# Output projection, its base and the layer norm statistics regrouped in a transformer block with a ternary feed-forward part

## The chip, the cores and the metric

The program runs on all 8 cores of one Trainium2 chip. Each core computes 256 of the 2048 tokens (half of one sequence) and needs nothing from another core. The time is that of the slowest core, in microseconds of the device, for one execution. The median of three executions of the kernel before is 111.66 us.

## The reference

The input x has 4 sequences of 512 tokens of width 128. Two blocks follow each other, both with the plain layer norm LN (epsilon 1e-5, no scale) before them and after them:

```python
x = x + LN(attention_block(LN(x)))
x = x + LN(ffn(LN(x)))

# attention_block(x): 16 heads of 64, keys and queries from scaled layer norms of x
p = softmax(q @ k.T / sqrt(128) + mask)          # the mask hits the last key of the first query
h = (p @ v) @ Wo + bo + x                        # x here is LN(input)
y = LN(h) * lnm_s + lnm_b
return gelu_tanh(y @ W1 + b1) @ W2 + b2 + h

# ffn(x): ternary weights, scales per output
h = silu((x @ w1.T) * w1_s) * ((x @ w2.T) * w2_s)
h = gelu((h @ h1.T) * h1_s);  h = gelu((h @ h2.T) * h2_s)
return (h @ w3.T) * w3_s
```

## The kernel before, in words

A core holds its 256 own tokens as two tiles of 128 partitions (QT = 2) and all 512 tokens of its sequence as keys and values. The 16 heads are worked through as 8 pairs. A loop over the pairs computes keys, queries, scores, their maxima, the shifted scores, the exponentials on ScalarE, and the products with the values; the float16 probabilities are kept as a high part (phi) and a low part (plo, made on GpSimd, for the last pairs partly on VectorE). There is no planner: every engine has its instructions in the order in which the code is written, and waits on semaphores.

The end of the attention is written out by hand in TensorE's program. `project(pairs)` (line 403) adds two products for each pair into the PSUM bank PROJECT: the pair's attention output, turned so that its features lie on the partitions (`attT`), against the pair's part of Wo. Each pair's part of attT is made in four steps: values on TensorE, reciprocal and scaling on VectorE (`normalise`, lines 836 and 840, releases `norm_made`), two transposes on TensorE (`turn_att`, line 392), and a scale and bias on VectorE (`attention_out`, line 846, releases `att_made`). The values of the last pair (`last_values`, lines 381 to 383) come in two halves: the first waits for GpSimd's last plo, the second for VectorE's (line 863). VectorE also makes xb, the layer norm of x plus bo (lines 921 and 924).

Behind the projection TensorE issues 13 products whose result nobody reads (`keep_warm`, line 420), while VectorE adds xb to the projection into SBUF (line 957) and starts the layer norm of h. `norm` is one helper for all four layer norms from there on (names h, a, x, o):

```python
for t in range(QT):
    ins = dve.bn_stats(tstat[k][:, t, :], src[:, t, :])          # line 930
done(ins)
for t in range(QT):
    ins = dve.bn_aggr(tmv[k][:, t, :], tstat[k][:, t, :])        # line 933
done(ins)
dve.tensor_scalar(trv[k][:], tmv[k][:, :, 1], EPS, None, ALU.add).then_inc(asked[k], 1)   # line 935
```

GpSimd then takes the power -0.5 (line 753, releases `rooted`), and VectorE scales (line 945), or scales and adds (line 948; there it has centred its source while GpSimd worked, line 940). `done` makes VectorE wait for its own result. After y come two transposes (line 410, into the bank TURN, which is the same bank as PROJECT), six transposes of the identity (line 416), the small MLP, the block's norm a, norm x, 18 more unread products beside those, the feed-forward part and the norm o. GpSimd adds b2 to h (line 757); TensorE adds that sum to the MLP's output by identity products (line 492). VectorE looks at the low halves of the ternary weights (lines 859 and 962); TensorE reads one number from it (line 501) and branches on it.

Of the kernel before, what the change touches and what calls it, by code (L numbers as in the profile page):

```python
# [18 lines left out]
P = 128  # L19
CORES = 8  # L20
B, S, D = 4, 512, 128
# [20 lines left out]
START_PRODUCTS, FILL_PRODUCTS, NORM_PRODUCTS, TWO_NORMS_PRODUCTS = 19, 6, 13, 18  # L42
# [45 lines left out]
TURN = PROJECT = KQ  # L88


def build(nc, a, out):
    with ExitStack() as stack:
# [3 lines left out]
        def sem(name):  # L96
# [51 lines left out]
        hid, blk = (zv[:].rearrange("p (n t d) -> p n t d", n=2, t=QT)[:, n] for n in range(2))  # L148
# [12 lines left out]
        tstat, tmv = ({k: tensor(f"{n}_{k}", [P, QT, w]) for k in NORMS} for n, w in (("tstat", 6), ("tmv", 2)))  # L161
# [8 lines left out]
                 "wfh_made xb_made steps h_out h_made hb2_made y_made y_turned yT_made m1_out m1_made m2_out lo_sized lo_turned lo_known a_made "  # L170
# [43 lines left out]
        with nc.Block() as block:  # L214
# [17 lines left out]
            def _(pe):  # L232
# [173 lines left out]

                def turn(src, ready, done):
# [66 lines left out]
                project(range(2))  # L474
# [3 lines left out]
                project(range(2, 4))  # L478
                turn_att(LAST)
                project(range(4, PAIRS)).then_inc(s["h_out"], 1)  # L480
# [232 lines left out]
            def _(pool):  # L713
                pool.memset(half[:], -0.5).then_inc(s["half_set"], 1)
                for u in range(2):
                    pool.memset(neg[u][:].bitcast(F32), 0.0).then_inc(s["neg_zeroed"], 1)
# [34 lines left out]
                def root(k):  # L751
                    pool.wait_ge(asked[k], 1)
                    pool.tensor_tensor(tr[k][:], trv[k][:], half[:].to_broadcast([P, QT]), ALU.pow).then_inc(rooted[k], 1)

                root("h")
                pool.wait_ge(s["y_made"], 1)
                pool.tensor_tensor(hb2[:], hid[:], row("b2").unsqueeze(1).to_broadcast([P, QT, D]), ALU.add)\
                    .then_inc(s["hb2_made"], 1)
# [13 lines left out]
            def _(dve):  # L772
# [154 lines left out]
                def norm(k, src, dst, plus=None, centred=None, meanwhile=None, made=None):  # L927

                    for t in range(QT):
                        ins = dve.bn_stats(tstat[k][:, t, :], src[:, t, :])  # L930
# [3 lines left out]
                    done(ins)  # L934
                    dve.tensor_scalar(trv[k][:], tmv[k][:, :, 1], EPS, None, ALU.add).then_inc(asked[k], 1)
# [19 lines left out]
                dve.wait_ge(s["xb_made"], 1)  # L955
                dve.wait_ge(s["h_out"], 1)
                dve.tensor_tensor(hid[:], ps[:, PROJECT, 0:QT * D].rearrange("p (t d) -> p t d", t=QT), xb[:], ALU.add).then_inc(s["h_made"], 1)
                dve.wait_ge(s["h_made"], 1)
                norm("h", hid, y).then_inc(s["y_made"], 1)
                low_halves(0)  # L960
# [102 lines left out]
```

## Time and profile before

| | |
|---|---|
| three executions, median (lowest to highest) | 111.66 us (111.20 to 112.02) |
| the profiled execution | 111.02 us |
| its span, slowest core (core 1) | 109.2 us (all cores 107.9 to 109.2) |
| TensorE matmul / weight load busy | 93.6 us (86%) / 72.3 us (66%) |
| VectorE busy | 80.1 us (73%) |
| ScalarE busy | 67.5 us (62%) |
| GpSimd busy | 50.4 us (46%) |
| chain that ended last | PE 57%, DVE 17%, POOL 7%, issue 6%, ACT 6%, DMA 4% |
| mean granted TensorE clock, by core | 0.978 to 0.990 |

PE is TensorE's matmul, PEld its weight load, DVE VectorE, ACT ScalarE, POOL GpSimd, SP SyncE. The span runs from the first to the last instruction of the core; the profiled execution's time is 1.8 us above it. A float32 product that isn't a transpose leaves two records in the trace; a transpose, or a product of 16 bit numbers, leaves one. A row "x8" stands for eight records; its duration runs from the start of the first to the end of the last, and records overlap.

### The profile page before, as it was taken

Reading aid. Unit: us, or ns where it says so; the run is one execution under the profiler, and the core shown is the slowest. Engines: PE = TensorE matmul, PEld = TensorE weight load, DVE = VectorE, ACT = ScalarE, POOL = GpSimd, SP = SyncE. Lnnn points to the kernel's source line nnn. Section 1 sums busy time; section 2 is a strip of 40 time slices with the busy share of each in tenths; the row PEclk is TensorE's granted clock in tenths of the full one; section 3 lists DMA queues with packets and bytes.
Section 4 is the critical chain, followed back from the end, with each engine's and each line's share of the span. In section 5 each row is a group of like instructions: output and inputs, shape, how many; then the busy total and the mean of one; then the engine's idle time right before and its main releaser. Section 6 shows DMA issues by size and latency. Waiting matters only on the chain.

```text
span 109.2 us, 2509 instructions; the slowest of 8 cores (107.9 to 109.2 us)
## 1 busy us (share of the span) xinstructions
PE 93.6 (86%) x1004; PEld 72.3 (66%) x1004; DVE 80.1 (73%) x174; ACT 67.5 (62%) x95; POOL 50.4 (46%) x48
## 2 busy tenths in 40 slices
PE   0299979799798999999999899988999979899910
PEld 0298433446567788796978789868758438699810
DVE  0355669889859698997979998796465844955962
ACT  4033965474899779595978868998017916752300
POOL 3145896000098938768383867240050222832520
PEclk9999999999999999999999999999999999999995
DMA  1998999850000000000000000000000000000001
GB/s 40 251 275 240 309 341 284 206 177 6 0 0 0 9 0 0 6 3 0 6 0 0 6 0 6 0 0 6 0 0 0 0 0 0 0 6 0 3 6 48
DMA packets 3180, 6.10 MB, mean 56 GB/s; under 512 B 352, under 2 KB 1120, under 8 KB 3168
## 3 DMA queue, kind: packets, MB, share of 16 engines
q1 hardware_dynamic: 2880, 5.77, 18.0%
q10 hardware_dynamic: 288, 0.16, 0.6%
q8 instruction: 9, 0.15, 0.6%
q14 instruction: 3, 0.02, 0.1%
HBM read 5.80 MB, written 0.13 MB: 54 GB/s over the span
## 4 chain that ended last, share of the span: by engine, by line
PE 57%; DVE 17%; POOL 7%; issue 6%; ACT 6%; DMA 4%; POOLq 1%; DVEq 0%; ACTq 0%
PE ps L340 10%; PE ps L235 6%; PE ps L416 5%; PE ps L300 5%; PE ps L281 4%; POOL plo L744 4%; DMA given<-in_given 4%; PE ps L362 3%; PE ps L326 3%; PE ps L363 3%; PE ps L364 3%; PE ps L509 2%; DVE neg L824 2%; PE ps L515 2%; DVE p L987 2%
## 5 line engine op out<-in xcount | busy, mean ns | idle before, releaser
L744 POOL TENSOR_TENSOR plo<-p,phi 128x1024 f16<-128x1024 f32 x14 | 30.0, 2144 | 24.3 <-ACT phi L634 22.1
L824 DVE TENSOR_REDUCE neg<-ps 128x2 fp32r<-128x1024 f32 x16 | 19.6, 1225 | 3.8 <-PE ps L303 3.6
L626 ACT ACTIVATE p<-ps 128x1024 f32<-128x1024 f32 x16 | 16.2, 1020 | 6.8 <-PE ps L340 6.8
L634 ACT ACTIVATE phi<-p 128x1024 f16<-128x1024 f32 x15 | 15.8, 1057 | 1.1
L362 PE MATMUL ps<-val,phi 128*128 128x65 f16 x112 | 11.7, 193 | 0.5 <-POOL plo L744 0.3
L363 PE MATMUL ps<-val,phi 128*128 128x64 f16 x112 | 11.7, 194 | 0.0
L364 PE MATMUL ps<-val,plo 128*128 128x65 f16 x112 | 11.6, 192 | 0.0
L362 PEld LDWEIGHTS ps<-val,phi 128*128 128x128 f16 x112 | 10.3, 96 | 1.1 <-issue 0.8
L363 PEld LDWEIGHTS ps<-val,phi 128*128 128x128 f16 x112 | 10.3, 97 | 0.1
L364 PEld LDWEIGHTS ps<-val,plo 128*128 128x128 f16 x112 | 10.3, 98 | 0.0
L416 PE MATMUL ps<-given 128*128 128x128 f32 x31 | 6.0, 365 | 4.8 <-DMA given<-in_given 4.8
L340 PE MATMUL ps<-qh,kh 64*128 64x256 f32 x64 | 9.8, 304 | 0.0
L340 PE MATMUL ps<-qh,kl 64*128 64x256 f32 x64 | 9.0, 278 | 0.0
L340 PE MATMUL ps<-ql,kh 64*128 64x256 f32 x64 | 9.0, 277 | 0.0
L281 PE MATMUL ps<-wv,zv 128*128 128x512 f32 x16 | 8.2, 615 | 0.8 <-DVE v_scales L871 0.8
L416 PEld LDWEIGHTS ps<-given 128*128 128x128 f32 x31 | 5.3, 194 | 4.8 <-DMA given<-in_given 4.8
L641 ACT ACTIVATE val<-ps,v_scales 128x512 f16<-128x512 f32 x8 | 5.5, 687 | 4.3 <-PE ps L281 4.0
L300 PE MATMUL ps<-kh,qh 64*128 64x512 f32 x32 | 7.9, 488 | 0.3 <-DVE wqk L846 0.3
L859 DVE TENSOR_REDUCE low_max<-wf 128x1 f32<-128x512 uint16 (+1 forms) x9 | 7.1, 795 | 0.0
L420 PE MATMUL ps<-phi 128*128 128x512 f16 x31 | 7.0, 379 | 0.0
L852 DVE SCALAR_TENSOR_TENSOR val<-ps,v_scales,val 128x512 f16<-128x512 f32 x8 | 5.9, 746 | 1.5 <-ACT val L641 1.4
L340 PEld LDWEIGHTS ps<-qh,kh 64*128 64x128 f32 x64 | 6.0, 185 | 1.1
(170 smaller groups left out, 233.5 us busy)
## 6 DMA issues: line engine op xcount, KB each, us to landing
wf<-in_wf SPq DMA_DIRECT2D x11, 256.0 KB, 9.7
wqk<-in_wk SPq DMA_DIRECT2D x1, 512.0 KB, 5.9
wqk<-in_wq SPq DMA_DIRECT2D x1, 512.0 KB, 7.2
wv<-in_wv SPq DMA_DIRECT2D x1, 512.0 KB, 8.2
wo<-in_wo SPq DMA_DIRECT2D x1, 512.0 KB, 13.2
x<-in_x SPq DMA_DIRECT2D x1, 256.0 KB, 3.9
rows<-in_rows SPq DMA_DIRECT2D x1, 192.0 KB, 9.6
w1m<-in_w1m SPq DMA_DIRECT2D x1, 128.0 KB, 12.0
```

The lines of the kernel that those rows point to most:

```text
L281: pe.matmul(ps[:, value_bank(n), :], zv[:, tile(n // 2)], wv[:, n % 2 * 512:n % 2 * 512 + 512], start=True, stop=True).then_inc(s["v_out"], 1)
L300: ins = pe.matmul(ps[:, SC + h, :], qh[u][HALF[h], tile(t)], kh[u][HALF[h], :], start=True, stop=t > 0)
L340: ins = pe.matmul(ps[:, ST + 2 * g + h, t * OWN_TOKENS:(t + 1) * OWN_TOKENS], w[HALF[h], at], m[HALF[h], :], start=False, stop=(t, n) == ( ...
L362: pe.matmul(dst, ph, v[:, 0:V1], start=t == 0, stop=False)
L363: pe.matmul(dst[:, 0:HD], ph, v[:, V_LO:VW], start=False, stop=False)
L364: ins = pe.matmul(dst, pl, v[:, 0:V1], start=False, stop=t == KT - 1)
L416: pe.transpose(ps[:, WARM, 0:P], ident[:], ident[:])
L626: act.activation(p32[g][:].rearrange("p h t n -> p (h t n)"), ps[:, ST + 2 * g:ST + 2 * g + 2, :].rearrange("p b n -> p (b n)"), ACT.Exp, ...
L634: act.activation(phi[j % 2][:, g].rearrange("p h t n -> p (h t n)"), p32[g][:].rearrange("p h t n -> p (h t n)"), ACT.Copy).then_inc(s["ph ...
L744: pool.tensor_tensor(plo[j % 2][:, g], p32[g][:], phi[j % 2][:, g], ALU.subtract).then_inc(s["plo_pool"], 1)
L824: dve.tensor_reduce(neg[j % 2][:, t, :].rearrange("p (h w) -> p h w", h=2)[:, :, 0], ps[:, SC:SC + 2, :], AX, ALU.max, negate=True).then_i ...
L859: return dve.tensor_reduce(low_max[:, n:n + 1], wf[:, first:end, :].bitcast(U16)[:, :, ::2], AXY, ALU.max)
```

## The change

Four things change. TensorE issues the projection of pairs 0 to 3 before the last values (it was 0 and 1), that of 4 and 5 after the transposes of pair 6, and that of 6 and 7 at the end (it was 4 to 7). The base xb is added into the same bank by two identity products (`add_base`) instead of by VectorE's add, so h stays in PSUM, and its statistics, its scaling and the sum with b2, now on VectorE, read it there; the transposes of y and z2 go to the bank PV instead. One of the 13 unread products goes. In all four norms the epsilon is no longer added by an instruction: `tstat` has nine columns, of which GpSimd sets the last three once at the start to (0, 0, EPS * D), a third group of count 0 that raises the aggregated variance by EPS, and the aggregate itself asks for the root.

```diff
-START_PRODUCTS, FILL_PRODUCTS, NORM_PRODUCTS, TWO_NORMS_PRODUCTS = 19, 6, 13, 18
+START_PRODUCTS, FILL_PRODUCTS, NORM_PRODUCTS, TWO_NORMS_PRODUCTS = 19, 6, 12, 18
...
-TURN = PROJECT = KQ
+TURN, PROJECT = PV, KQ
...
-        tstat, tmv = ({k: tensor(f"{n}_{k}", [P, QT, w]) for k in NORMS} for n, w in (("tstat", 6), ("tmv", 2)))
+        tstat, tmv = ({k: tensor(f"{n}_{k}", [P, QT, w]) for k in NORMS} for n, w in (("tstat", 9), ("tmv", 2)))
...
+                def add_base():
+
+                    pe.wait_ge(s["xb_made"], 1)
+                    for t in range(QT):
+                        pe.matmul(ps[:, PROJECT, tile(t)], ident[:], xb[:, t, :], start=False, stop=False)
...
                 pe.wait_ge(s["wo_in"], 16)
-                project(range(2))
+                project(range(4))
                 last_values(0)
                 last_values(1)
                 turn_att(LAST - 1)
-                project(range(2, 4))
+                add_base()
+                project(range(4, 6))
                 turn_att(LAST)
-                project(range(4, PAIRS)).then_inc(s["h_out"], 1)
+                project(range(6, PAIRS)).then_inc(s["h_out"], 1)
...
                 pool.memset(half[:], -0.5).then_inc(s["half_set"], 1)
+                for k in NORMS:
+                    pool.memset(tstat[k][:, :, 6:8], 0.0)
+                    pool.memset(tstat[k][:, :, 8:9], EPS * D)
...
                 def root(k):
                     pool.wait_ge(asked[k], 1)
-                    pool.tensor_tensor(tr[k][:], trv[k][:], half[:].to_broadcast([P, QT]), ALU.pow).then_inc(rooted[k], 1)
+                    pool.tensor_tensor(tr[k][:], tmv[k][:, :, 1], half[:].to_broadcast([P, QT]), ALU.pow).then_inc(rooted[k], 1)
 
                 root("h")
-                pool.wait_ge(s["y_made"], 1)
-                pool.tensor_tensor(hb2[:], hid[:], row("b2").unsqueeze(1).to_broadcast([P, QT, D]), ALU.add)\
-                    .then_inc(s["hb2_made"], 1)
...
                     for t in range(QT):
-                        ins = dve.bn_stats(tstat[k][:, t, :], src[:, t, :])
+                        ins = dve.bn_stats(tstat[k][:, t, 0:6], src[:, t, :])
                     done(ins)
                     for t in range(QT):
                         ins = dve.bn_aggr(tmv[k][:, t, :], tstat[k][:, t, :])
-                    done(ins)
-                    dve.tensor_scalar(trv[k][:], tmv[k][:, :, 1], EPS, None, ALU.add).then_inc(asked[k], 1)
+                    ins.then_inc(asked[k], 1)
+                    dve.wait_ge(asked[k], 1)
...
-                dve.wait_ge(s["xb_made"], 1)
                 dve.wait_ge(s["h_out"], 1)
-                dve.tensor_tensor(hid[:], ps[:, PROJECT, 0:QT * D].rearrange("p (t d) -> p t d", t=QT), xb[:], ALU.add).then_inc(s["h_made"], 1)
-                dve.wait_ge(s["h_made"], 1)
+                hid = ps[:, PROJECT, 0:QT * D].rearrange("p (t d) -> p t d", t=QT)
                 norm("h", hid, y).then_inc(s["y_made"], 1)
+                dve.tensor_tensor(hb2[:], hid, row("b2").unsqueeze(1).to_broadcast([P, QT, D]), ALU.add).then_inc(s["hb2_made"], 1)
```

How the instructions stand on TensorE in front of the last values (L381 to L383), in the kernel before and then in the changed one (given holds the identity, wqk is the memory of attT):

```order
L363 MATMUL ps<-val,phi 128x64
L364 MATMUL ps<-val,plo 128x65
L403 MATMUL ps<-wo,wqk 128x128 x4
L381 MATMUL ps<-val,phi 128x65
L382 MATMUL ps<-val,phi 128x64
```

```order
L363 MATMUL ps<-val,phi 128x64
L364 MATMUL ps<-val,plo 128x65
L403 MATMUL ps<-wo,wqk 128x128 x8
L381 MATMUL ps<-val,phi 128x65
L382 MATMUL ps<-val,phi 128x64
```

Four projection products, those of pairs 2 and 3, have moved ahead of the last values.

On TensorE from the end of the last values to the transposes of y, in the kernel before and then in the changed one (L392 are the transposes of pair 6 and then of pair 7, L420 and L426 the unread products):

```order
L383 MATMUL ps<-val,plo 128x65
L392 MATMUL ps<-given,att 128x128 x2
L403 MATMUL ps<-wo,wqk 128x128 x4
L392 MATMUL ps<-given,att 128x128 x2
L403 MATMUL ps<-wo,wqk 128x128 x8
L420 MATMUL ps<-phi 128x512 x13
L410 MATMUL ps<-given,z 128x128 x2
```

```order
L383 MATMUL ps<-val,plo 128x65
L392 MATMUL ps<-given,att 128x128 x2
L411 MATMUL ps<-xb,given 128x128 x2
L403 MATMUL ps<-wo,wqk 128x128 x4
L392 MATMUL ps<-given,att 128x128 x2
L403 MATMUL ps<-wo,wqk 128x128 x4
L426 MATMUL ps<-phi 128x512 x12
L416 MATMUL ps<-given,z 128x128 x2
```

Two base products have come in between the two pairs of transposes, and the block behind the second pair has four products where it had eight.

On VectorE from the last attention output to the weights' maxima, before and then in the changed kernel (zv is the memory of h, z that of y, hb the sum with b2):

```order
L846 TENSOR_SCALAR wqk<-ps,v_scales,given 128x256
L957 TENSOR_TENSOR zv<-ps,xb 128x256
L930 BN_STATS tstat_h<-zv 128x6 x2
L933 BN_AGGR tmv_h<-tstat_h 128x2 x2
L935 TENSOR_SCALAR trv_h<-tmv_h 128x2
L945 TENSOR_SCALAR z<-zv,tmv_h,tr_h 128x128 x2
L859 TENSOR_REDUCE low_max<-wf 128x1 x2
```

```order
L853 TENSOR_SCALAR wqk<-ps,v_scales,given 128x256
L937 BN_STATS tstat_h<-ps 128x6 x2
L940 BN_AGGR tmv_h<-tstat_h 128x2 x2
L952 TENSOR_SCALAR z<-ps,tmv_h,tr_h 128x128 x2
L965 TENSOR_TENSOR hb<-ps,rows 128x256
L866 TENSOR_REDUCE low_max<-wf 128x1 x2
```

The add and the epsilon's instruction have gone, and the sum with b2 has come in behind the scaling.

## Rows read from the trace of the kernel before

**Rows 1.** page, part 2: TensorE's granted clock, tenths, in 40 slices of the span

```profile
PEclk9999999999999999999999999999999999999995
```

**Rows 2.** timeline, PE, attention tail: start us, us, what, count, [idle before <-releaser]

```profile
70.95 1.14 PE L403 MATMUL ps<-wo,wqk 128*128 128x128 f32 x8
...
72.42 0.20 PE L381 MATMUL ps<-val,phi 128*128 128x65 f16 x1 [0.34 <-POOL plo L744]
...
73.50 0.20 PE L381 MATMUL ps<-val,phi 128*128 128x65 f16 x1 [0.18 <-DVE plo L863]
...
74.24 0.41 PE L392 MATMUL ps<-given,att 128*128 128x128 f32 x2
...
74.49 1.06 PE L403 MATMUL ps<-wo,wqk 128*128 128x128 f32 x8
...
75.84 0.44 PE L392 MATMUL ps<-given,att 128*128 128x128 f32 x2 [0.29 <-DVE att L840]
...
76.12 1.95 PE L403 MATMUL ps<-wo,wqk 128*128 128x128 f32 x16
```

**Rows 3.** timeline, DVE, the end of the same stretch

```profile
76.32 0.54 DVE L846 TENSOR_SCALAR wqk<-ps,v_scales,given 128x256 f32<-128x256 f32 x1 [0.53 <-PE ps L392]
```

**Rows 4.** timeline, all engines, the normalisation of h

```profile
77.90 2.97 PE L420 MATMUL ps<-phi 128*128 128x512 f16 x13
...
78.17 0.42 DVE L957 TENSOR_TENSOR zv<-ps,xb 128x256 f32<-128x256 f32 x1 [1.31 <-PE ps L403]
...
78.63 0.49 DVE L930 BATCH_NORM_STATS2 tstat_h<-zv 128x6 f32<-128x128 f32 x2
...
79.15 0.25 DVE L933 BATCH_NORM_AGGREGATE tmv_h<-tstat_h 128x2 f32<-128x6 f32 x2
...
79.44 0.17 DVE L935 TENSOR_SCALAR trv_h<-tmv_h 128x2 f32<-128x2 f32 x1
...
79.69 0.70 POOL L753 TENSOR_TENSOR tr_h<-trv_h,half 128x2 f32<-128x2 f32 x1 [7.32 <-DVE trv_h L935]
...
80.42 0.60 DVE L945 TENSOR_SCALAR z<-zv,tmv_h,tr_h 128x128 f32<-128x128 f32 x2 [0.82 <-POOL tr_h L753]
...
81.08 0.44 PE L410 MATMUL ps<-given,z 128*128 128x128 f32 x2 [0.21 <-DVE z L945]
```

**Rows 5.** timeline, all engines, the other three normalisations

```profile
83.31 0.16 DVE L962 TENSOR_REDUCE lo_size<-low_max 128x1 f32<-128x9 f32 x1
...
84.68 0.49 DVE L930 BATCH_NORM_STATS2 tstat_a<-ps 128x6 f32<-128x128 f32 x2 [1.20 <-PE ps L496]
...
86.55 0.61 DVE L948 SCALAR_TENSOR_TENSOR x<-zv,tr_a,x 128x128 f32<-128x128 f32 x2 [0.19 <-POOL tr_a L753]
...
89.64 0.44 PE L410 MATMUL ps<-given,z 128*128 128x128 f32 x2 [0.70 <-DVE z L945]
...
106.60 0.61 DVE L948 SCALAR_TENSOR_TENSOR res<-z,tr_o,x 128x128 f32<-128x128 f32 x2 [0.50 <-POOL tr_o L753]
```

**Rows 6.** lines by form, DVE, 68 to 110 us: busy us, mean ns of one | idle

```profile
L846 DVE TENSOR_SCALAR wqk<-ps,v_scales,given 128x256 f32<-128x256 f32 x3 | 1.6, 544 | 1.1 <-PE ps L392 1.1
...
L945 DVE TENSOR_SCALAR z<-zv,tmv_h,tr_h 128x128 f32<-128x128 f32 x2 | 0.6, 344 | 0.8 <-POOL tr_h L753 0.8
...
L940 DVE TENSOR_SCALAR zv<-ps,tmv_a 128x128 f32<-128x128 f32 x2 | 0.6, 330 | 0.0
...
L940 DVE TENSOR_SCALAR z<-z,tmv_o 128x128 f32<-128x128 f32 x2 | 0.5, 282 | 0.0
```

**Rows 7.** timeline, DVE, the start of the kernel

```profile
5.53 0.38 DVE L789 BATCH_NORM_AGGREGATE mv<-stat 128x2 f32<-128x6 f32 x4
...
10.05 0.81 DVE L803 TENSOR_SCALAR zk<-ps,given 128x512 f32<-128x512 f32 x1 [1.16 <-PE ps L430]
```

**Rows 8.** timeline, the first transposes and GpSimd's first work on data

```profile
4.84 4.31 PE L416 MATMUL ps<-given 128*128 128x128 f32 x19 [4.84 <-DMA given<-in_given]
...
4.86 0.29 POOL L720 CAST ident_r<-given 128x128 fp32r<-128x128 f32 x1 [3.23 <-DMA given<-in_given]
```

More of the change, by code:

```diff
@@ L147, in build @@
         y, z2 = z[:, 0:QT, :], z[:, QT:2 * QT, :]
-        hid, blk = (zv[:].rearrange("p (n t d) -> p n t d", n=2, t=QT)[:, n] for n in range(2))
+        blk = zv[:, QT * D:2 * QT * D].rearrange("p (t d) -> p t d", t=QT)
         x1, res = (tensor(n, [P, QT, D]) for n in ("x1", "res"))
@@ L169, in build @@
                  "sc_out max_twice max_made max_turned shift_made st_out exp_made phi_made phi_dve plo_pool plo_dve pv_out recip_made norm_made att_turned att_made "
-                 "wfh_made xb_made steps h_out h_made hb2_made y_made y_turned yT_made m1_out m1_made m2_out lo_sized lo_turned lo_known a_made "
+                 "wfh_made xb_made steps h_out hb2_made y_made y_turned yT_made m1_out m1_made m2_out lo_sized lo_turned lo_known a_made "
                  "x1_made z2_made z2_turned z2_hi z2_lo z2_joined gate_out up_out silu_made gated f_hi f_lo_pool f_lo_dve "
```

## The prediction

> **What bounds the kernel now.** I read the granted clock first [rows 1]: nine tenths or more in every slice but the last, which reads 5. Then the chain of waits: from 70 us on it passes between TensorE and VectorE, with GpSimd in each normalisation and ScalarE between the layers. So I read the timeline of that stretch. All times are starts in core 1's span of 109.2 us; the other cores show the same durations, shifted.
>
> TensorE's attention tail [rows 2]: four projection products (8 records, each float32 product leaves two) at 70.95, a wait of 0.34 us for GpSimd's last low part, 24 value products, a wait of 0.18 for VectorE's, 24 more, two transposes, 8 records of projection at 74.49, a wait of 0.29 for the last att, two transposes at 75.84, then 16 records from 76.12 to 78.07. Inside that last block only the last pair needs the VectorE instruction that begins at 76.32 and lasts 0.54 [rows 3]: twelve of the sixteen records are work that has been ready long before and stands behind the last arrival. Then comes the normalisation of h [rows 4]: add, statistics, aggregate, epsilon, root on GpSimd, scale, transposes at 81.08. Beside it TensorE runs 13 filler products from 77.90, (2.97 - 0.38) / 12 = 0.216 apart, done before the transposes are asked for. Three more normalisations follow the same pattern [rows 5].
>
> **Part 1: projection order.** Record distance in that code is (1.95 - 0.28) / 15 = 0.111 [rows 2]. Eight more records in front of the last values move their first half from 72.42 to 70.95 + 1.14 + 8 x 0.111 - 0.17 = 72.81 (the 0.17 is the overlap of a record with its follower), a delay of 0.39. The 24 products take 74.24 - 73.50 = 0.74, so the second half can start at 72.81 + 0.74 = 73.55. It starts at 73.50 today, held by VectorE's low part. I charge 0.05: the two old waits absorb the rest. Were they not there, it would be 0.39.
>
> Behind the next two transposes stand 4 base records and 8 projection records where 8 stood: 74.49 + 0.05 + 12 x 0.111 = 75.87, against 75.84 + 0.05 at which att is there. A tie; the base products fill the wait of 0.29 and cost nothing more (without it, 4 x 0.111 = 0.44). Their operand xb stands on VectorE ahead of pair 6's scale and bias, which in turn stands ahead of the last att: its wait can't end last. Queued behind it is only the projection.
>
> After the last transposes, pair 6 has its 4 records, done by 76.8, and pair 7 waits for VectorE: 76.32 + 0.05 + 0.54 + 0.05 = 76.96. Four records from a standing start take 0.28 for two (76.12 - 75.84), 0.11 and the last one's 0.28: end at 77.62, against 78.07. **Gain 0.45.**
>
> **Part 2: h from the bank.** The add at 78.17 and its hand-over go: the statistics start where the add did. That is 78.63 - 78.17 = 0.46, plus some 0.06 since one wait stands there in place of two; a start behind TensorE's transposes comes 0.04 after them (75.84 + 0.44 and 76.32, [rows 2, 3]), the add's came 0.10 after. Epsilon's own instruction goes: from 79.44 to 79.69 is 0.25, while a direct hand-over to GpSimd costs about 0.07 behind the aggregate's end at 79.41, so GpSimd starts at 79.48 and not 79.69: 0.20 less [rows 4]. The scaled y ended at 80.42 + 0.60 = 81.02, 2.95 after the projection; now 2.95 - 0.46 - 0.06 - 0.20 = 2.23 after it.
>
> Unknown here: the scale now reads PSUM. Bounds: the centring takes 330 ns from PSUM and 282 from SBUF [rows 6], 0.05 each; with two pointers, 256 elements from PSUM take 544 ns and 512 take 0.81 us [rows 6, 7], 1.04 ns an element, so 128 would take 411 against the 344 of an SBUF pair's instruction [rows 6]. That is 0.067 each, 0.13 the pair. From below: nothing. The statistics cost the same from either memory, 0.49 the pair [rows 4, 5]. I take 0.05: ready at 2.28, transposes asked for at 2.28 + 0.06 = 2.34 (81.08 against 81.02 today).
>
> But TensorE is not free then. Twelve fillers start 0.17 before the projection's end (77.90 against 78.07) and hold it until -0.17 + 12 x 0.216 = 2.42. So the transposes start 2.42 behind 77.62, at **80.04**, against 3.01 behind 78.07, at 81.08. The stage gives 0.59, and both parts together 1.04. The reads from PSUM are costed at nothing because the fillers cover up to 0.08 of them; beyond, they come at full price. The nearest row in time, the pair of 0.60 [rows 4], contains the same overlap of its two instructions.
>
> The Trainium skill, "VectorE: DVE Perf Modes", section on the TRN2 errata, speaks against this part: its cycle table has 62 cycles more of fixed cost for each VectorE instruction with a PSUM source, and its perf-mode section takes the double rate for float32 away there. As an estimate from that page, 0.065 for each of two statistics and 0.13 for each of two scales would add 0.39 and push the transposes to about 80.3, the forecast to 110.4. The statistics' equal durations disagree with it, the centring's 48 ns agree in sign.
>
> b2's sum moves from GpSimd to VectorE behind y: 0.42 (the add it resembles, [rows 4]), so it lands at 77.62 + 2.28 + 0.42 = 80.3, and TensorE reads it only behind the eight transposes that start at 80.04 and the MLP's first layer. It pushes VectorE's maxima of the weights back by 0.35; the last reduction behind them ends at 83.31 + 0.16 = 83.47 today [rows 5], in the new count at 83.47 - 1.12 + 0.35 = 82.7. Its reader on TensorE stands behind the products that release the statistics at 84.68 today [rows 5], 83.6 then. Nothing; with this cover of 0.9 gone it would cost its 0.42.
>
> **Part 3: epsilon in the other three norms.** 0.20 each by the same rows. In the first VectorE's own centring runs beside the root; the scale waits 0.19 for GpSimd [rows 5], and VectorE, which also drops the epsilon instruction, is ready for it at 86.36 or a little less, when the root now arrives at 86.35: full gain. Before the second one's transposes TensorE stands 0.70 idle [rows 5], so 0.40 comes through. The last waits 0.50 for GpSimd. Against it stands an aggregate of nine numbers where there were six, which no row shows. Two take 0.25, four 0.38 [rows 4, 7]: 0.065 for each more, with six inputs. Nine inputs add at most half of that to each, 0.07 for a norm, if all of it goes by inputs, and nothing if none does. I take 0.03, nearest to those rows. So 3 x 0.17 = **0.51**; in h it hides behind the fillers, for the most part.
>
> **At nothing.** Eight memsets on GpSimd: it sits idle 3.23 us until the first data [rows 8]; each would need 0.40 to show. The turn bank: two sets of transposes into another bank whose last readers are long done.
>
> **Sum.** 1.04 + 0.51 = 1.55. The profiled execution took 111.02, 1.8 outside its span: 109.5. It lies 0.64 under the median of the runs, 111.66; the forecast for the median is 111.66 - 1.55 = **110.1**.
>
> **Rivals.**
> (a) The split is not absorbed: the 0.39 in front of the last values carries through to the projection, as it does if the value products behind sixteen float32 records follow each other at more than 0.030, or if the second half does not stand ready behind the first. Then 1.2: 110.45. Against it, the waits of 0.34 and 0.18 are there in every core. 12%.
> (b) A PSUM source costs a fixed extra on each VectorE instruction, and the long aggregates are dear: by the 0.067 above on four instructions in a row, and 0.07, y is asked for at 2.23 + 0.27 + 0.07 + 0.06 = 2.63, 0.21 past the fillers, and the other norms lose 0.12 more: 1.55 - 0.33 = 1.22, so 110.4. The statistics' equal rows speak against it. 15%. The Trainium skill, "VectorE: DVE Perf Modes", states such an extra, as told above.
> (c) Slower: with one filler fewer and a new wait of 0.18 between pairs 6 and 7, TensorE's clock falls to its lower level, 1.2 GHz, in the h stage. The opening transposes show what a slow array costs: 19 in 4.31, 0.22 apart, where a float32 record later comes every 0.111 [rows 2, 8]; the slices read 9 there too, so this is a bound from another place. Twelve fillers at double distance are +2.6, the eight transposes +0.9, so 110.1 + 3.5 = 113.6. It decides once about seven fillers run slow. Against it: the waits before shrink, 0.34 and 0.29 go, 0.21 [rows 4] goes, 0.70 becomes 0.30, and the clock stood through all of them [rows 1]; it fell only once TensorE had no work at all. 4%. The Trainium skill, "TensorE: Matmul & The Clock Gate", Part 1, says the same of an engine that goes idle; this trace shows no fall while the fillers run.
> (d) The h part does not do what it says: the fillers were what h's transposes waited for all along, or another wait of equal length appears. Then only 0.45, the one filler (0.22) and 0.4 of the 0.51 remain: 1.1, 110.6. Against it, the wait of 0.21 after 13 fillers. 5%.
> The forecast itself has 64%.
>
> **Numbers.** The forecast's own range, with bounds of 1.3 to 1.75 and medians that scatter by 0.4 (111.2 to 112.02), is 109.6 to 110.7. With (a) and (b) the range of 8 in 10 is 109.4 to 111.0. About 1% is what can be told from no change. Faster by over 1% (under 110.54) takes nearly all of the forecast and some half of (a) and (b): 0.75; within 1%: 0.21; slower: 0.04.
>
> **What would show it.** Right: no wait before the first half of the last values; a new wait of some 0.2 before pair 7; projection to transposes 2.4; no idle TensorE ahead of them; the fillers named as what came last; each root starting 0.07 behind its aggregate. Wrong: a wait before the transposes of h, aggregates over 0.2 us each, scales from PSUM over 0.4, the second half of the last values after 73.6, or a clock under 1.00 before the end.

## The result

| | before | changed |
|---|---|---|
| median, first comparison | 111.43 us (111.09 to 112.02, 4 runs) | 109.69 us (109.30 to 110.96, 4 runs) |
| median, a later comparison | 111.15 us (11 runs) | 109.70 us (109.50 to 110.02, 6 runs) |
| profiled execution | 111.02 us | 109.59 us |
| span of the slowest core | 109.2 us | 107.7 us |

The ratio to before is 0.985 (95% interval 0.9808 to 0.9892) in the first comparison and 0.9864 (0.9831 to 0.9896) in the later one: 1.67 and 1.51 us faster, with intervals of about 1.2 to 2.1 and 1.2 to 1.9. The profiled executions differ by 1.43. The forecast was 1.55 us and 110.1 us. Runs in a slower state, in which the chip is at times (110.96 of the first four), are in the medians but in no ratio.

The page of the changed kernel, its granted clock by slice and its chain of waits, shows the clock untouched until the last slice, as [rows 1] did:

```profile
PEclk9999999999999999999999999999999999999996
...
PE 57%; DVE 14%; DMA 8%; ACT 6%; issue 6%; POOL 5%; SPq 1%; POOLq 1%; DVEq 0%; ACTq 0%
```

VectorE's share of the chain is 14% where it was 17%, GpSimd's 5% where it was 7%. The 8% of DMA are a weight's transfer at the start of the kernel; in a second profile of the same kernel DMA has 4%, as before.

The timeline from the first projection record to y's transposes, all engines, value products and weight loads left out but for the first; columns as in [rows 2]. This is core 5, and core 1 stood there before: only distances within the stretch are to be compared.

```profile
70.86 2.03 PE L403 MATMUL ps<-wo,wqk 128*128 128x128 f32 x16
...
72.73 0.19 PE L381 MATMUL ps<-val,phi 128*128 128x65 f16 x1
...
74.18 0.41 PE L392 MATMUL ps<-given,att 128*128 128x128 f32 x2
...
74.43 0.68 PE L411 MATMUL ps<-xb,given 128*128 128x128 f32 x4
...
74.95 1.06 PE L403 MATMUL ps<-wo,wqk 128*128 128x128 f32 x8
...
75.84 0.38 PE L392 MATMUL ps<-given,att 128*128 128x128 f32 x2
...
76.06 0.61 PE L403 MATMUL ps<-wo,wqk 128*128 128x128 f32 x4
...
76.27 0.54 DVE L853 TENSOR_SCALAR wqk<-ps,v_scales,given 128x256 f32<-128x256 f32 x1 [0.54 <-PE ps L392]
...
76.86 0.71 PE L403 MATMUL ps<-wo,wqk 128*128 128x128 f32 x4 [0.19 <-DVE wqk L853]
...
77.41 2.75 PE L426 MATMUL ps<-phi 128*128 128x512 f16 x12
...
77.61 0.50 DVE L937 BATCH_NORM_STATS2 tstat_h<-ps 128x6 f32<-128x128 f32 x2 [0.80 <-PE ps L403]
...
78.14 0.26 DVE L940 BATCH_NORM_AGGREGATE tmv_h<-tstat_h 128x2 f32<-128x9 f32 x2
...
78.49 0.70 POOL L763 TENSOR_TENSOR tr_h<-tmv_h,half 128x2 f32<-128x2 f32 x1 [6.20 <-DVE tmv_h L940]
...
79.30 0.73 DVE L952 TENSOR_SCALAR z<-ps,tmv_h,tr_h 128x128 f32<-128x128 f32 x2 [0.89 <-POOL tr_h L763]
...
79.94 0.41 DVE L965 TENSOR_TENSOR hb<-ps,rows 128x256 f32<-128x256 f32 x1
...
80.08 0.44 PE L416 MATMUL ps<-given,z 128*128 128x128 f32 x2
```

Sixteen records now stand ahead of the last values, and the wait of 0.34 us of [rows 2] is gone. Pair 7's four records are alone behind VectorE's last instruction and wait 0.19 for it. The projection ends at 76.86 + 0.71 = 77.57. Statistics start 0.04 later, not 0.56. But two things stand here that [rows 4] did not have: the scale L952 takes 0.73 where L945 took 0.60, and it starts at 79.30, 0.11 after the root's end at 79.19, where it was 0.03 (79.69 + 0.70 and 80.42).

The rest of the changed kernel, in the same view, answers to [rows 5] and [rows 8]:

```profile
4.21 0.29 POOL L730 CAST ident_r<-given 128x128 fp32r<-128x128 f32 x1 [2.30 <-DMA given<-in_given]
...
82.14 0.61 PE L499 MATMUL ps<-hb,given 128*128 128x128 f32 x4
...
82.64 0.16 DVE L968 TENSOR_REDUCE lo_size<-low_max 128x1 f32<-128x9 f32 x1
...
83.57 0.38 PE L508 MATMUL ps<-given,lo_size 128*1 128x128 f32 x2
...
85.35 0.61 DVE L955 SCALAR_TENSOR_TENSOR x<-zv,tr_a,x 128x128 f32<-128x128 f32 x2
...
86.86 0.70 POOL L763 TENSOR_TENSOR tr_x<-tmv_x,half 128x2 f32<-128x2 f32 x1 [1.61 <-DVE tmv_x L940]
...
87.67 0.60 DVE L952 TENSOR_SCALAR z<-x,tmv_x,tr_x 128x128 f32<-128x128 f32 x2 [0.88 <-POOL tr_x L763]
...
88.33 0.44 PE L416 MATMUL ps<-given,z 128*128 128x128 f32 x2 [0.38 <-DVE z L952]
...
105.08 0.61 DVE L955 SCALAR_TENSOR_TENSOR res<-z,tr_o,x 128x128 f32<-128x128 f32 x2 [0.34 <-POOL tr_o L763]
```

And the durations on VectorE, grouped by form, from 66 to 109 us (busy us, mean ns of one | idle before):

```profile
L952 DVE TENSOR_SCALAR z<-ps,tmv_h,tr_h 128x128 f32<-128x128 f32 x2 | 0.7, 406 | 0.9 <-POOL tr_h L763 0.9
...
L952 DVE TENSOR_SCALAR z<-x,tmv_x,tr_x 128x128 f32<-128x128 f32 x2 | 0.6, 344 | 0.9 <-POOL tr_x L763 0.9
...
L940 DVE BATCH_NORM_AGGREGATE tmv_h<-tstat_h 128x2 f32<-128x9 f32 x2 | 0.3, 174 | 0.0
```

Same instruction, 406 ns from the bank and 344 from SBUF; the aggregate of nine numbers 174 ns where that of six has 166 ns in the kernel before.

To compare kernels I read the same distances in all 8 cores of each profile and took their median; the cores of one kernel agree within 0.04 us in each, most within 0.02, unless told otherwise. x1 and res stand for the start of the scale that writes them. In us:

| distance | before | changed | order only | bank only | epsilon only | one wait | 13 fillers | no fillers | scale from SBUF | half pair | single waits |
|---|---|---|---|---|---|---|---|---|---|---|---|
| first projection record to last values | 1.47 | 1.87 | 1.87 | 1.47 | 1.47 | 1.87 | 1.87 | 1.86 | 1.86 | 1.86 | 1.87 |
| to the last transposes | 4.89 | 4.98 | 4.92 | 4.97 | 4.89 | 4.98 | 4.98 | 4.98 | 4.97 | 4.92 | 4.98 |
| to the projection's end | 7.12 | 6.71 | 6.71 | 7.14 | 7.12 | 6.71 | 6.71 | 6.71 | 6.70 | 6.71 | 6.71 |
| from there to the statistics of h | 0.57 | 0.04 | 0.57 | 0.04 | 0.56 | 0.04 | 0.04 | 0.04 | 0.04 | 0.04 | 0.04 |
| root's end to scale, h | 0.04 | 0.11 | 0.03 | 0.04 | 0.11 | 0.04 | 0.11 | 0.11 | 0.11 | 0.04 | 0.03 |
| scale of h, the pair | 0.60 | 0.73 | 0.60 | 0.73 | 0.60 | 0.73 | 0.73 | 0.73 | 0.60 | 0.73 | 0.73 |
| projection's end to y's transposes | 3.01 | 2.51 | 3.01 | 2.62 | 2.89 | 2.43 | 2.64 | 2.50 | 2.43 | 2.43 | 2.43 |
| y's transposes to statistics of a | 3.60 | 3.60 | 3.60 | 3.60 | 3.60 | 3.60 | 3.55 | 3.6 to 5.2 | 3.55 | 3.60 | 3.60 |
| statistics of a to x1 | 1.87 | 1.67 | 1.87 | 1.86 | 1.69 | 1.67 | 1.67 | 1.67 | 1.68 | 1.67 | 1.66 |
| x1 to z2's transposes | 3.09 | 2.97 | 3.09 | 3.09 | 2.98 | 2.91 | 2.97 | 2.97 | 2.97 | 2.90 | 2.90 |
| root's end to scale, o | 0.10 | 0.10 | 0.10 | 0.10 | 0.10 | 0.10 | 0.10 | 0.10 | 0.10 | 0.10 | 0.03 |
| w3 scale of the output to res | 2.32 | 2.13 | 2.32 | 2.32 | 2.14 | 2.14 | 2.14 | 2.14 | 2.13 | 2.13 | 2.06 |

The feed-forward part between z2's transposes and the output takes 14.62 to 14.65 in all of them. So the change is worth 0.41 + 0.50 + 0.20 + 0.12 + 0.19 = 1.42 us by its trace, which is the fall of the profiled execution, 1.43.

### The profile page after: what moved, and what is told of

It reads as the page before. It is cut to its first block, busy times and chain, and to the rows that moved or that the text cites. A ratio compares the mean times of both kernels' runs of the same rounds, so it can differ in the third digit from the quotient of the medians.

```text
span 107.7 us, 2520 instructions; the slowest of 8 cores (106.4 to 107.7 us)
## 1 busy us (share of the span) xinstructions
PE 94.0 (87%) x1007; PEld 72.6 (67%) x1007; DVE 79.8 (74%) x170; ACT 67.3 (63%) x95; POOL 49.9 (46%) x55
## 4 chain that ended last, share of the span: by engine, by line
PE 57%; DVE 14%; DMA 8%; ACT 6%; issue 6%; POOL 5%; SPq 1%; POOLq 1%; DVEq 0%; ACTq 0%
PE ps L340 10%; DMA wqk<-in_wq 8%; PE ps L235 6%; PE ps L300 5%; PE ps L281 4%; POOL plo L754 4%; PE ps L403 3%; PE ps L362 3%; PE ps L326 3%; PE ps L363 3%; PE ps L364 3%; PE ps L426 2%; DVE neg L831 2%; PE ps L522 2%; PE ps L516 2%
## 5 line engine op out<-in xcount | busy, mean ns | idle before, releaser
L426 PE MATMUL ps<-phi 128*128 128x512 f16 x30 | 6.8, 379 | 0.0
```

Source lines behind the costliest of these rows:

```text
L426: pe.matmul(ps[:, WARM, :], phi[0][:, 0, 0, 0, 0:P], phi[0][:, 0, 0, :, :].rearrange("p t n -> p (t n)"), start=True, stop=True)
```

## Experiments: the three parts alone

**Order alone.** The kernel before, with the three `project` calls changed:

```diff
-project(range(2))
+project(range(4))
...
-project(range(2, 4))
+project(range(4, 6))
...
-project(range(4, PAIRS)).then_inc(s["h_out"], 1)
+project(range(6, PAIRS)).then_inc(s["h_out"], 1)
```

> The kernel before with only the new order of the projection (0 to 3 ahead of the last values, 4 and 5 behind the transposes of pair 6, 6 and 7 at the end), VectorE's add and 13 fillers kept. Theory (the rows add up): from the first projection record to the projection's end 6.7 us in place of 7.12, because pair 7 alone stands behind its last arrival; nothing else moves; time 0.4 us lower (ratio 0.996). Rival (the delay in front of the last values carries through): 7.0 us or more, time within 0.1 us of before.

Measured: 6.71 us to the projection's end, ratio 0.9979 (0.9947 to 1.0011). Its timeline, TensorE, the last records of the projection:

```profile
76.13 0.44 PE L392 MATMUL ps<-given,att 128*128 128x128 f32 x2 [0.29 <-DVE att L840]
...
76.41 0.61 PE L403 MATMUL ps<-wo,wqk 128*128 128x128 f32 x4
...
77.21 0.71 PE L403 MATMUL ps<-wo,wqk 128*128 128x128 f32 x4 [0.19 <-DVE wqk L846]
```

The wait for att is still there (0.29), since no base products fill it; the new wait of 0.19 stands before pair 7, and 0.41 us are gone. The delay of 0.40 ahead of the last values left 0.03 on the last transposes. The rival that it carries through falls. The time alone, with an interval that holds 1, would not have told.

**Bank alone.** The base as identity products, h in the bank, 12 fillers, with the old order and the old epsilon. Of the change's diff, the calls of `project` above and the parts on `tstat` are left out; its main lines:

```diff
-TURN = PROJECT = KQ
+TURN, PROJECT = PV, KQ
...
                 turn_att(LAST - 1)
+                add_base()
                 project(range(2, 4))
...
-                dve.tensor_tensor(hid[:], ps[:, PROJECT, 0:QT * D].rearrange("p (t d) -> p t d", t=QT), xb[:], ALU.add).then_inc(s["h_made"], 1)
-                dve.wait_ge(s["h_made"], 1)
+                hid = ps[:, PROJECT, 0:QT * D].rearrange("p (t d) -> p t d", t=QT)
                 norm("h", hid, y).then_inc(s["y_made"], 1)
```

> The kernel before with only the base as two identity products and h kept in the bank (b2's sum on VectorE, turn bank PV, 12 fillers), old projection order, epsilon still added by its instruction. Theory: first projection record to the projection's end 7.15 to 7.2 us (four records more before the last transposes, of which 0.05 show), projection's end to y's transposes 2.6 us in place of 3.01 (0.46 and 0.06 saved, 0.13 lost on the scale from PSUM); time 0.3 to 0.35 us lower. Rival (the fillers bound this stage): 2.42 us and 0.5 us lower. Rival (PSUM sources slow everything): 2.8 us, 0.15 us lower.

Measured: 2.62 us from the projection's end to y's transposes, 7.14 us to that end; 0.37 us in all, ratio 0.9962 (0.9936 to 0.9988). The timeline, GpSimd's root and what follows it:

```profile
79.17 0.70 POOL L760 TENSOR_TENSOR tr_h<-trv_h,half 128x2 f32<-128x2 f32 x1 [6.82 <-DVE trv_h L939]
...
79.90 0.73 DVE L949 TENSOR_SCALAR z<-ps,tmv_h,tr_h 128x128 f32<-128x128 f32 x2 [0.81 <-POOL tr_h L760]
```

79.17 + 0.70 = 79.87, and the scale starts 0.03 later: with the epsilon's instruction in between, there is no gap, bank or not. The scale itself has the 0.73. Of the three answers named ahead, the first is the measured one. The four base records cost 0.02 us, so they do fill a wait.

**Epsilon alone.** The kernel before with nine columns, eight memsets and the root asked for by the aggregate:

```diff
+                for k in NORMS:
+                    pool.memset(tstat[k][:, :, 6:8], 0.0)
+                    pool.memset(tstat[k][:, :, 8:9], EPS * D)
...
-                    done(ins)
-                    dve.tensor_scalar(trv[k][:], tmv[k][:, :, 1], EPS, None, ALU.add).then_inc(asked[k], 1)
+                    ins.then_inc(asked[k], 1)
+                    dve.wait_ge(asked[k], 1)
```

> The kernel before with only the third group in the statistics. Theory: each norm loses the 0.20 us of the epsilon's instruction and gets 0.02 us for the longer aggregate; in h and x, where the scale now stands behind two waits in a row, 0.07 us more is given back; so h 0.11, x 0.11, a 0.20, o 0.19 us shorter, 0.6 us in all (ratio 0.9945). Rival (the 0.07 us in h and x comes from reading the variance with a stride or from the bank, not from the two waits): h 0.18 us shorter here, since h lies in SBUF.

Measured: h 0.12, a 0.18, x 0.11, o 0.18 us shorter, 0.59 in all; ratio 0.9922 (0.9898 to 0.9945). The timeline around the root of h, here with h in SBUF:

```profile
79.01 0.70 POOL L756 TENSOR_TENSOR tr_h<-tmv_h,half 128x2 f32<-128x2 f32 x1 [7.13 <-DVE tmv_h L936]
...
79.82 0.60 DVE L948 TENSOR_SCALAR z<-zv,tmv_h,tr_h 128x128 f32<-128x128 f32 x2 [0.89 <-POOL tr_h L756]
```

79.71 to 79.82 is 0.11. The gap has come with the epsilon's group and not with the bank. Whether it is the second wait or the variance read with a stride, this run does not tell; the next one does. The three parts alone give 0.41 + 0.37 + 0.59 = 1.37, together 1.42: they add up within 0.02 in each distance, and no part hides another's gain.

## Experiments: what ends last before y's transposes

The prediction said the fillers do, at 2.42 us. The changed kernel shows 2.51, as its first deviation.

**One wait.** VectorE's own wait for the aggregate stays only where its next instruction needs it:

```diff
                     ins.then_inc(asked[k], 1)
-                    dve.wait_ge(asked[k], 1)
+                    if plus is not None:
+                        dve.wait_ge(asked[k], 1)
```

> The changed kernel without VectorE's own wait for the aggregate in the norms h and x, whose next VectorE instruction waits for GpSimd's root anyway. Theory (an instruction behind two waits starts 0.10 us after the last one's releaser, behind one wait 0.04 us): root's end to scale 0.04 us instead of 0.11 in both norms; y's transposes then stand at the fillers' end, 2.43 us after the projection's end in place of 2.51; time 0.1 to 0.15 us lower than the changed kernel's, not distinguishable by the time, but by the trace. Rival (the gap comes from the strided or longer operand): both gaps stay at 0.11.

Measured: both gaps 0.04 and 0.03, y's transposes at 2.43, x 2.91; ratio 0.9871 (0.9818 to 0.9923), by time not to be told from the changed kernel. The timeline of h:

```profile
78.54 0.70 POOL L763 TENSOR_TENSOR tr_h<-tmv_h,half 128x2 f32<-128x2 f32 x1 [6.21 <-DVE tmv_h L940]
...
79.28 0.73 DVE L953 TENSOR_SCALAR z<-ps,tmv_h,tr_h 128x128 f32<-128x128 f32 x2 [0.82 <-POOL tr_h L763]
```

79.24 to 79.28: an instruction with the same operands, from the same bank, with the same strided variance starts 0.07 earlier because one wait less stands ahead of it, although the dropped wait had long been met.

It is not the count of waits alone that costs this, as other records of the changed kernel show. Of two waits in front of an instruction, the one written second in the code has a record of its own on VectorE's sequencer, and the one written first has none. By source line, and then in the timeline, of core 5:

```profile
L949 DVEq EVENT_SEMAPHORE  x4: 21/21/21, 79.2 to 105.0; - x4
...
L917 DVEq EVENT_SEMAPHORE  x1: 21/21/21, 67.8 to 67.8; - x1
```

```profile
68.33 1.02 ACT L633 ACTIVATE p<-ps 128x1024 f32<-128x1024 f32 x1 [0.54 <-PE ps L340]
...
69.38 0.69 DVE L918 CAST phi<-p 128x1024 f16<-128x1024 f32 x1 [0.33 <-ACT p L633]
```

L949 is the wait for the root, written second, once in each of the four norms; in the kernel with one wait that record is left in a and o alone. In h it starts at 79.2, when the root ends, lasts 21 ns, and the scale follows at 79.30. L918 has two waits as well, for ScalarE (line 916) and, written second, for TensorE (line 917). There the second was over at 67.8 and the first ends last: L918 starts at 69.38, 0.03 after 68.33 + 1.02 = 69.35. So the 0.07 are paid where the wait that ends last is the one with its own record, and not where it is the other. In all eight cores the first kind starts 0.10 to 0.11 after its releaser, the second 0.03. Writing the wait for the root ahead of the other might then do as much as dropping one; no run tried it.

**The scale's source.** The changed kernel, norm h scaled from xb in SBUF; y holds other data, so the output is not the reference's.

```diff
-ins = dve.tensor_scalar(dst[:, t, :], src[:, t, :], tmv[k][:, t, 0:1], tr[k][:, t:t + 1],
+ins = dve.tensor_scalar(dst[:, t, :], (xb if k == "h" else src)[:, t, :], tmv[k][:, t, 0:1], tr[k][:, t:t + 1],
```

> The changed kernel with the scale of norm h reading xb in SBUF in place of h in the bank, so y is computed from other data of the same shape; the statistics still read the bank. Theory (the two scales cost 0.13 us more for their PSUM source): the pair takes 0.60 us, VectorE is done 2.32 us after the projection's end and the fillers then are what ends last: transposes at 2.43 in place of 2.51. Rival (the 0.13 comes from VectorE beside other readers of the bank, or from the longer aggregate): the pair stays at 0.73.

Measured: the pair 0.60, VectorE done 2.32 us after the projection, transposes at 2.43. The timeline of core 1:

```profile
77.13 2.75 PE L426 MATMUL ps<-phi 128*128 128x512 f16 x12
...
79.01 0.60 DVE L952 TENSOR_SCALAR z<-xb,tmv_h,tr_h 128x128 f32<-128x128 f32 x2 [0.89 <-POOL tr_h L763]
...
79.72 0.39 PE L416 MATMUL ps<-given,z 128*128 128x128 f32 x2
```

So 0.13 us belong to the PSUM source. VectorE ends at 79.61, and the transposes start at 79.72, 12 x 0.216 = 2.59 behind the fillers' start: now the fillers are last, as the prediction had it, at 2.43 for its 2.42. The one execution took 112.31 us, and that says nothing of this stretch. In core 5, which ended last, the granted clock was 0.51 from 13.4 to 20.3 us, 1.4 us after TensorE had come out of 1.73 us without work; from the first projection record on, its distances are those of the other cores.

**13 fillers**, in the changed kernel:

```diff
-START_PRODUCTS, FILL_PRODUCTS, NORM_PRODUCTS, TWO_NORMS_PRODUCTS = 19, 6, 12, 18
+START_PRODUCTS, FILL_PRODUCTS, NORM_PRODUCTS, TWO_NORMS_PRODUCTS = 19, 6, 13, 18
```

> The changed kernel with 13 fillers ahead of y's transposes in place of 12. Theory (VectorE releases them at 2.51 us after the projection's end, 12 fillers hold TensorE until 2.42, 13 until 2.64): transposes at 2.64, 0.13 us later than with 12; everything behind shifts by that. Rival (the fillers already were what ended last with 12): 0.22 us later, at 2.73.

Measured: 2.64, in one execution of 110.15 us. Timeline:

```profile
77.97 2.97 PE L426 MATMUL ps<-phi 128*128 128x512 f16 x13
...
79.85 0.73 DVE L952 TENSOR_SCALAR z<-ps,tmv_h,tr_h 128x128 f32<-128x128 f32 x2 [0.89 <-POOL tr_h L763]
...
80.78 0.38 PE L416 MATMUL ps<-given,z 128*128 128x128 f32 x2
```

The scale ends at 80.58 and the transposes wait for the fillers until 80.78. The step is 0.13 and not a filler's 0.216, so with 12 it is VectorE that ends last, by 0.09. When TensorE comes back to back from the fillers, the transposes run 0.06 us shorter and y's transposes to statistics of a take 3.55 for 3.60; the net loss by these two rows is 0.08.

**No fillers**, in the changed kernel:

```diff
-START_PRODUCTS, FILL_PRODUCTS, NORM_PRODUCTS, TWO_NORMS_PRODUCTS = 19, 6, 12, 18
+START_PRODUCTS, FILL_PRODUCTS, NORM_PRODUCTS, TWO_NORMS_PRODUCTS = 19, 6, 0, 18
```

> The changed kernel without any fillers ahead of y's transposes, so that TensorE has no work for about 2.4 us. Rival c of the prediction (the clock falls in the h stage once TensorE is left idle): the granted clock falls after the pause, and from y's transposes to the statistics of norm a it takes 4.5 us or more in place of 3.60; time 1 us or more over the changed kernel's. Other theory (a pause of this length is ridden out): 3.60, time as the changed kernel's, 0.985 of before. I lean to the fall, in some of the cores at least.

Measured: ratio 1.0005 (0.9977 to 1.0032): the whole gain of the change is lost again. The stretch from y's transposes to the statistics of a by core is 5.00, 4.90, 3.60, 5.02, 5.00, 3.60, 3.60, 5.20 us: five cores of eight are slow. The busy time by windows (stretch, then each engine's busy us and its instructions, the granted clock, DMA), core 0 and then core 2 of this kernel, 80 to 84 us:

```profile
80.00:84.00 4.00, 4.00 (x21) 3.60 (x19) 1.90 (x3) 2.09 (x4) 0.00 (x0) 0.63 0.00 0
```

```profile
80.00:84.00 4.00, 3.71 (x26) 3.11 (x26) 3.09 (x6) 2.43 (x4) 0.00 (x0) 1.00 0.00 0
```

The same two cores in the timeline, the six transposes behind y's:

```profile
79.48 1.39 PE L422 MATMUL ps<-given 128*128 128x128 f32 x6
```

```profile
80.56 0.82 PE L422 MATMUL ps<-given 128*128 128x128 f32 x6
```

A mean of 0.63 is a clock that stood at half, 1.2 GHz, for about three quarters of the stretch, and the transposes then take 1.39 for 0.82. TensorE had been idle for 2.50 us before in the one core and 2.51 in the other, so the pause alone does not say which core falls. In its ten executions four to eight cores show a mean clock under 0.980, where the changed kernel's ten have one such core in all; the slowest core sets the time. So the mechanism of the slower rival exists, at a price of 1.3 to 1.6 us in that stretch, but none of the waits that the change leaves was followed by such a fall, in any core of the changed kernel's two traces.

## Experiments: candidates

**Half a pair moved, 11 fillers, one wait.** On top of the one wait, the product of pair 5 for the second tile goes behind the last transposes, into the wait before pair 7:

```diff
-project(range(4, 6))
+project(range(4, 5))
+half_pair(5, 0)
 turn_att(LAST)
-project(range(6, PAIRS)).then_inc(s["h_out"], 1)
+half_pair(5, 1)
+project(range(6, PAIRS)).then_inc(s["h_out"], 1)
```

> A candidate: the changed kernel without the second wait in norms h and x, with 11 fillers, and with one of the two products of pair 5 (and its weight load) moved behind the last transposes, into TensorE's wait of 0.19 us before pair 7. Theory: last transposes at 4.92 us after the first projection record (4.98), projection's end at 6.65 (6.71), y's transposes 2.43 us after it, bound by VectorE and no longer by 12 fillers, x 2.91 (2.97): 0.2 us below the changed kernel, ratio to before 0.983. Rival (the moved product delays pair 7): end at 6.75 or more.

Measured: last transposes at 4.92 as expected, but the projection's end at 6.71 and not 6.65, no gain there; ratio 0.9847 (0.9820 to 0.9873), where 0.983 was expected. Timeline, core 5, the last transposes and what waits for them:

```profile
76.09 0.44 PE L392 MATMUL ps<-given,att 128*128 128x128 f32 x2
...
76.57 0.54 DVE L859 TENSOR_SCALAR wqk<-ps,v_scales,given 128x256 f32<-128x256 f32 x1 [0.53 <-PE ps L392]
```

The transposes start 0.06 earlier but take 0.44, where in the changed kernel they take 0.38: there TensorE arrives from its products just as att is ready, here it stands and waits. VectorE starts at 76.57, 0.04 after their end, in both. The expectation had left this out: a wait before a pair of float32 transposes costs 0.06 beyond the wait. The 12th filler, which would have ended at 2.42, was no limit either, VectorE being at 2.38 + 0.05. All that this kernel gains is the one wait's.

**Single waits.** The one wait, 11 fillers, and in norms a and o the centring and the root counted on one semaphore:

```diff
-                        done(ins)
-                    dve.wait_ge(rooted[k], 1)
+                        ins.then_inc(rooted[k], 1)
+                    dve.wait_ge(rooted[k], 1 if plus is None else 2)
```

> The changed kernel with every scale of a norm behind one wait only: the second wait dropped in h and x, and in a and o VectorE's centring and GpSimd's root counted on one semaphore; 11 fillers. Theory (two waits ahead of an instruction cost 0.07 us once the second is met): root's end to scale falls from 0.11 to 0.04 in h and x and from 0.10 to 0.04 in o; in a nothing is gained, since there VectorE's centring ends 0.04 ahead of the scale. In all 0.2 us below the changed kernel (0.08 + 0.06 + 0.06). Rival (the gap in a and o belongs to the form with two tensors, not to the waits): o keeps 0.10.

Measured: o's gap 0.03, 2.06 us; h 2.43, x 2.90; a unchanged within 0.01. Timeline of o:

```profile
104.58 0.71 POOL L763 TENSOR_TENSOR tr_o<-tmv_o,half 128x2 f32<-128x2 f32 x1 [2.14 <-DVE tmv_o L940]
...
105.32 0.62 DVE L956 SCALAR_TENSOR_TENSOR res<-z,tr_o,x 128x128 f32<-128x128 f32 x2 [0.28 <-POOL tr_o L763]
```

That is 104.58 + 0.71 = 105.29 and 105.32, in the last norm too, which settles that the gap goes with the second wait and not with the form of the instruction. By the trace the kernel stands 0.08 + 0.07 + 0.07 + 0.01 = 0.23 us below the changed one. The changed kernel ran beside it:

> The changed kernel itself, beside the candidate and on the same chip. Theory: ratio to before 0.985 to 0.987 (1.43 us by the trace is 0.9871, 1.67 by the first runs 0.985), and 0.2 us above the candidate, which five rounds may not tell apart.

Measured: single waits 109.29 us (109.14 to 109.83), ratio 0.9831 (0.9798 to 0.9864); the changed kernel 109.70 (109.50 to 110.02), ratio 0.9864 (0.9831 to 0.9896). The intervals overlap; that the candidate is the faster rests on the trace's distances, in every core, and on medians that agree in sign. In the changed kernel's norm o the root's wait, the one with its own record, ends last, so this run would come out the same whether the count of waits decides or which of them ends last; the rows of L918 above tell these apart.

## Why the prediction was right, and where its steps were off

The time lay inside the range, and the gain, forecast at 1.55, was 1.43 by the profiled executions and 1.67 and 1.51 by the ratios. By the trace the sum was 0.12 too high. That the median came out at 109.69, 0.4 below the forecast, is no merit of it: 0.23 of that is the median of before, which a fourth run put at 111.43 and not 111.66, and the rest lies within the scatter of the runs. Step by step:

- **Projection order, 0.45 forecast, 0.41 measured.** Last values at 1.87 (forecast 1.86), no wait before them, the two old waits absorbing the delay as said; wait before pair 7 0.19 (forecast 0.18). Two things missed by small amounts. The twelve records between the transposes take 75.84 - 74.43 = 1.41 and not 12 x 0.111 = 1.33, so the last transposes come 0.09 later than before and not 0.05. But they take 0.38 and not 0.44, so that VectorE's instruction behind them is 0.04 later than before (76.27 - 70.86 = 5.41 against 76.32 - 70.95 = 5.37), as forecast. What is left of the 0.04 is at the end: pair 7's four records from a standing start take 0.71, where the prediction added up 0.28 + 0.11 + 0.28 = 0.67.
- **The add and its hand-over, 0.52 forecast, 0.53 measured** (0.57 to 0.04).
- **The epsilon's instruction, 0.20 forecast.** The root starts 0.07 to 0.08 after the aggregate as said, and not 0.28. The aggregate costs 0.02 more, forecast 0.03 and the bound 0.07.
- **The scale from the bank, 0.05 forecast, 0.13 measured: a mis-sized term.** The upper bound, taken from the scale of 256 elements less half its elements (411 ns against a measured 406), was the right one; the row that I judged nearest, the centring with one pointer, was not, although it was the same engine and tile size.
- **"TensorE is not free then" was the step that failed.** VectorE was ready at 2.45 and not at 2.28: 0.08 of the scale, 0.07 of a second wait that the change puts ahead of it, 0.02 of the aggregate. So the transposes came at 2.51, VectorE's, and not at 2.42, the fillers': 0.09 of the gain that was forecast for this stage. I had read the diff's new wait as the replacement of `done` and did not see that the instruction which used to separate it from the wait for the root had gone. That the same 0.07 was in the rows of before, as 0.10 from TensorE's last record to the add behind two waits, I had used for the gain of the first part and not for the loss of the second.
- **Norms a, x, o: 0.17 each forecast, 0.20, 0.12 and 0.19 measured.** x has the second wait; in a, VectorE's centring and the root are there for the scale at the same time (it starts 0.04 after the one's end and 0.10 after the other's), without idle time, as computed. The sum is 0.51, the forecast's, by compensation.
- **Costed at nothing, and so it was:** the eight memsets take 0.28 us together out of GpSimd's idle time, of which 2.30 are left in core 5; the sum with b2 ends at 80.35, and TensorE reads it at 82.14. The last reduction ends 82.80 - 70.86 = 11.94 us after the first projection record, 0.19 later than forecast (82.7 - 70.95 = 11.75), but its reader on TensorE starts only at 83.57.
- **Rivals.** (a) falls by the order alone. (b)'s extra is right for the scale, 0.062 each, and wrong for the statistics, 290 and 286 ns (PSUM and SBUF); as a mechanism for all instructions it falls. The Trainium skill, "VectorE: DVE Perf Modes", has both a fixed extra for PSUM sources and the loss of a double rate there (sections on the TRN2 errata and on PSUM operands). Here the extra depends on the form: 0.062 us with two pointers, 0.048 or less with one (330 against 282), 0.005 or less for statistics. The 0.39 that the prediction estimated from that page for this stage is 0.13 to 0.14 in the runs. (c) did not occur, and the kernel without fillers shows at what price it would. (d) falls with the 0.50 that this stage gives, and the 13 fillers show that 12 were not what ended last.

A chance of 0.75 for over 1% went by the sum; what uncertainty there was lay in which of two nearly equal arrivals was last, worth 0.1 us either way.

## What to carry to other kernels

When a change removes an instruction between two waits of one engine, the waits fall together onto the next instruction: look for them, and drop the one that the other implies or join both on one semaphore. They cost 0.07 us here only where the wait that ended last was the one written second. When two arrivals meet within a tenth of a microsecond, as the fillers and y here, work out both to the end, and take the bound for an unknown duration from the row with the same form, even if its size differs: here that row was within 5 ns. Products that only keep the clock up are worth their place as long as they end before the work that they cover; one too many costs what it sticks out (13 for 12: 0.08 us), and none at all cost the whole gain of the change (ratio 1.0005 against 0.985 and 0.9864). Eleven kept the clock up as well as twelve; how few would do was not tried.

## What the runs showed of the hardware

- An instruction of VectorE behind one wait started 0.03 to 0.04 us after its releaser's end. Behind two waits it was 0.10 to 0.11 where the wait that ended last was the one with a record of its own (add, scale, scale and add; from PSUM and SBUF; releaser TensorE or GpSimd), and 0.03 where it was the other (L918).
- A pair of float32 transposes took 0.44 us from a standing start and 0.38 to 0.39 behind other products.
- After a pause of 2.5 us of TensorE the granted clock stood at half in five cores of eight (mean 0.63 over four microseconds in core 0), and not in the other three with the same pause. A pause of 1.73 us early in one core of another run was followed by a fall too, 1.4 us after it had ended; in the kept traces no wait of up to 1.00 us between two products was.
- Float32 statistics of 128 elements took 286 ns from SBUF and 290 from PSUM, a scale with two pointers 344 and 406. An aggregate took 166 ns from six numbers and 174 from nine.
